# Mode mixing of a spectral token mixer with unpadded 32x32 weights on four diagonal strips of TensorE

## The chip, the cores and the metric

The kernel runs on one NeuronCore of one Trainium2 chip. The metric is the device time of one execution in microseconds (us). Engine names: PE is TensorE (PEld are its weight loads), DVE is VectorE, ACT is ScalarE, POOL is GpSimd, and SP only issues DMAs and waits.

## What is computed

128 sequences of 128 tokens with 256 channels pass through three blocks: a spectral token mixer, a causal attention block and a feed-forward block with block-wise quantised operands. The change lies in the first. There the embedded tokens `x` are taken through a real Fourier transform along the tokens, the first 32 modes are mixed by small complex matrices, and the result is transformed back:

```python
xb = x.reshape(B, T, 8, 32).transpose(0, 2, 1, 3)      # 8 blocks of 32 channels
x_ft = jnp.fft.rfft(xb, axis=2, norm='ortho')
xr, xi = real and imaginary part of x_ft[:, :, :32, :]
out_r = einsum('nmij,bnmj->bnmi', Wr, xr) - einsum('nmij,bnmj->bnmi', Wi, xi)
out_i = einsum('nmij,bnmj->bnmi', Wr, xi) + einsum('nmij,bnmj->bnmi', Wi, xr)
out_r, out_i = softshrink(out_r, 0.01), softshrink(out_i, 0.01)
```

`Wr` and `Wi` hold one 32x32 matrix for each of 8 channel blocks and 32 modes. Everything here is float32.

## The kernel before, in words

The program is a row of stages. Each is a block in which the engines run side by side, and all engines leave a stage together, so nothing of one stage overlaps the next.

**Set-up (lines 181 to 432).** SP and ACT issue the loads of all weights. DVE prepares tables and quantises the feed-forward weights in steps that each wait for the one before (`quantise`, L383); its two large scratch areas `q_y` and `q_p` (L208) lie in the memory of `spectrum`, which the set-up does not need otherwise. PE transposes the quantised weights (L425). ACT makes rounded copies of the two MLP weights, `w1` and `w2` (L298, L299), waits for the last four loads (L300) and is then through. POOL gathers the table rows of the first 32 sequences (L312; the helper `gather` is at L166 to L176): it copies an index column (L170), waits until the gather before the last one has landed, and issues an indirect DMA (L174).

**Embedding (L437 to L530).** For each sequence PE transposes the gathered rows (L499), multiplies them by a table with 65 rows (L506) and applies the Fourier matrix to both halves of the channels (L513). DVE rotates the phases, ACT writes the result into `spectrum[P, 2, 64, 128]`: partition = channel within a half, then half, then mode and real or imaginary part, then sequence. SP stores the embedding.

**Mixing (L537 to L607).** A half of the channels has four blocks of 32 on its 128 partitions. The four 32x32 matrices of a mode stand on the diagonal of a 128x128 tile that is zero elsewhere: `w_r`, `w_i` and `w_n = -w_i`, each [128, 32 modes, 128]. POOL and DVE zero `w_r` and `w_i` (L551, L595), SP then loads 16 blocks into the diagonals for a half (L563), ACT negates `w_i` into `w_n` (L572), and PE begins. For the second half SP waits until PE has done the first one, because the tiles are the same, and loading and negating are done again. PE does a mode in three matmuls (L586, L589, L590): `w_r` on 256 columns (real and imaginary part of 128 sequences), then `w_n` and `w_i` on 128 columns each, added in PSUM. Two modes are a pair and fill one of four PSUM tiles `ps_mix`. DVE clips a pair (L602) and writes the softshrunk result back into `spectrum` (L605).

**Token mixer and later stages.** The next stage (L613 on) begins when DVE has written the last pair: POOL picks modes out of `spectrum` (L680), PE turns and inverts them (L745, L755), DVE adds the residual that SP has loaded (L666, L816). Its MLP, the attention and the feed-forward block follow.

Of the kernel before, what the change touches and what calls it, by code (L numbers as in the profile page):

```python
# [28 lines left out]
P = 128  # L29
# [5 lines left out]
QBLOCK = 16  # L35
# [6 lines left out]
def after(eng, sem, value):  # L42

    if not isinstance(value, int) or value > 0:
        eng.wait_ge(sem, value)
# [31 lines left out]
def tower(nc, a, c, out):  # L77
    B, T = a["x"].shape[1], a["x"].shape[0]
    V, FEAT = a["table"].shape
    D = a["fte_w"].shape[1]  # L80
    M = FEAT // 2
# [4 lines left out]
    HALVES = D // P  # L86
# [7 lines left out]
    with ExitStack() as whole:  # L94
        def sb_in(stack):
            return lambda name, shape, dt=F32: stack.enter_context(nc.sbuf_tensor(name, shape, dt))
# [4 lines left out]
        def sem(name):  # L101
            return whole.enter_context(nc.semaphore(name))
# [51 lines left out]
        spec_stack = ExitStack()  # L154
        spectrum = spec_stack.enter_context(nc.sbuf_tensor("spectrum", [P, HALVES, MC, B], F32))
        feats_stack = ExitStack()
        fb = sb_in(feats_stack)
# [23 lines left out]
        with ExitStack() as ph:  # L181
# [10 lines left out]
            w1 = tb("w1", [P, HALVES, HID])  # L192
            w2 = tb("w2", [P, HIDT, D])
            b1 = tb("b1", [P, HIDT])
# [14 lines left out]
            ps_t = [pb(f"ps_t{i}", [P, 512]) for i in range(4)]  # L209
            ps_b = pb("ps_b", [P, HIDT])  # L210

            loaded_tables, loaded_embed, loaded_rows, loaded_weights = (
# [48 lines left out]
            def _(act):  # L261
# [37 lines left out]
                nc.scalar.copy(w2h[:, :, :], w2[:, :, :]).then_inc(mlp_high, 1)  # L299
                act.wait_ge(loaded_weights, 16 * WEIGHTS)  # L300

            @block.gpsimd
# [234 lines left out]
        with ExitStack() as ph:  # L537
            tb, pb = sb_in(ph), ps_in(ph)
            w_r = tb("w_r", [P, M, P])
            w_i = tb("w_i", [P, M, P])  # L540
            w_n = tb("w_n", [P, M, P])
            clipped = [tb(f"clipped{s}", [P, 2, 2, B]) for s in range(2)]
            ps_mix = [pb(f"ps_mix{s}", [P, 2, 2, B]) for s in range(4)]
            mix_zeroed, mix_loaded, mix_negated = sem("mix_zeroed"), sem("mix_loaded"), sem("mix_negated")
            mix_done, mix_clipped, mix_written = sem("mix_done"), sem("mix_clipped"), sem("mix_written")
            PAIRS = M // 2
            block = ph.enter_context(nc.Block())

            @block.gpsimd
            def _(pool):  # L550
                nc.gpsimd.memset(w_r[:, :, :], 0.0).then_inc(mix_zeroed, 1)  # L551

            @block.sync
            def _(sp):
                for h in range(HALVES):
                    if h == 0:
                        sp.wait_ge(mix_zeroed, 2)
                    else:
                        sp.wait_ge(mix_done, h * PAIRS)
                        sp.wait_ge(mix_negated, h)  # L560
                    for n in range(NB4):
                        for tile, name in ((w_r, "afno_wr"), (w_i, "afno_wi")):
                            sp.dma_start(tile[n * BS:(n + 1) * BS, :, n * BS:(n + 1) * BS],  # L563
                                         a[name][h * NB4 + n, :, :, :]).then_inc(mix_loaded, 16)

            @block.scalar
            def _(act):
                for h in range(HALVES):
                    act.wait_ge(mix_loaded, 16 * 2 * NB4 * (h + 1))
                    if h:  # L570
                        act.wait_ge(mix_done, h * PAIRS)
                    nc.scalar.mul(w_n[:, :, :], w_i[:, :, :], -1.0).then_inc(mix_negated, 1)  # L572

            @block.tensor
            def _(pe):
                for h in range(HALVES):
                    pe.wait_ge(mix_loaded, 16 * 2 * NB4 * (h + 1))
                    pe.wait_ge(mix_negated, h + 1)
                    for q in range(PAIRS):
                        n = h * PAIRS + q  # L580
                        after(pe, mix_written, n - 3)
                        for e in range(2):
                            m = 2 * q + e
                            acc = ps_mix[n % 4]
                            re, im = spectrum[:, h, 2 * m, :], spectrum[:, h, 2 * m + 1, :]
                            nc.tensor.matmul(acc[:, e, :, :].rearrange("p c b -> p (c b)"), w_r[:, m, :],  # L586
                                             spectrum[:, h, 2 * m:2 * m + 2, :].rearrange("p c b -> p (c b)"),
                                             start=True, stop=False, skip_group_check=True)
                            nc.tensor.matmul(acc[:, e, 0, :], w_n[:, m, :], im, start=False, stop=False, skip_group_check=True)  # L589
                            last = nc.tensor.matmul(acc[:, e, 1, :], w_i[:, m, :], re, start=False, stop=True, skip_group_check=True)  # L590
                        last.then_inc(mix_done, 1)

            @block.vector
            def _(dve):
                nc.vector.memset(w_i[:, :, :], 0.0).then_inc(mix_zeroed, 1)  # L595
                for h in range(HALVES):
# [11 lines left out]

# [1035 lines left out]
```

## Time and profile before

| what | value |
|---|---|
| median of 3 runs | 4314.35 us (4314.04 to 4316.25) |
| the profiled execution's own time | 4314.44 us |
| its span, first to last instruction | 4312.7 us |
| PE busy | 3953.4 us (92% of the span) |
| DVE, ACT, POOL busy | 3276.3, 1930.0, 1667.2 us |
| mean granted clock of TensorE | 0.945 |

### The profile page before, as it was taken

The numbers are of one execution on the slowest core, as the hardware profiler recorded it, in microseconds if no ns is written. First come the engines' busy times: TensorE is split into PE (matmuls) and PEld (weight loads), VectorE is DVE, ScalarE is ACT, GpSimd is POOL, SyncE is SP. The second block draws the span as 40 slices with busy tenths as digits, with TensorE's granted clock in tenths as the row PEclk, the third lists the DMA queues.
The fourth block names the chain that finished last, engine by engine and source line by source line (L and its number), as shares of the span: only waits on it lengthen the run. The fifth ranks groups of instructions, "written<-read, shape, count | busy, mean of one in ns | idle before, by whom it ended". The sixth has DMA issues, their size and how long they took to land. (4 is left out here: it accounts for less than half of the span.)

```text
span 4312.7 us, 83570 instructions
## 1 busy us (share of the span) xinstructions
PE 3953.4 (92%) x23492; PEld 2891.5 (67%) x23492; DVE 3276.3 (76%) x6686; ACT 1930.0 (45%) x3604; POOL 1667.2 (39%) x1983
## 2 busy tenths in 40 slices
PE   2999689999999699999999999999979999999999
PEld 1666578888888466666666666666656666666666
DVE  5444467777776577777777777777769999999998
ACT  1222044444444355555555555555544444444444
POOL 5441044444444433333333333333323434344433
PEclk8555799999999899999999999999999999999999
DMA  3221111111111100000000000000011111111111
GB/s 96 62 62 52 27 39 40 39 39 39 39 39 35 46 27 29 29 29 29 29 29 29 29 29 29 29 29 29 28 32 46 45 46 45 46 45 46 45 46 40
DMA packets 191793, 169.26 MB, mean 39 GB/s; under 512 B 36849, under 2 KB 188402, under 8 KB 191474
## 3 DMA queue, kind: packets, MB, share of 16 engines
q1 hardware_dynamic: 181426, 156.06, 11.8%
q10 hardware_dynamic: 6208, 8.20, 0.6%
q0 software_dynamic: 4096, 4.20, 0.5%
q8 instruction: 35, 0.57, 0.1%
q14 instruction: 28, 0.23, 0.0%
HBM read 99.05 MB, written 69.34 MB: 39 GB/s over the span
## 5 line engine op out<-in xcount | busy, mean ns | idle before, releaser
L1451 PE MATMUL ps_gu<-w_gu,ff_xqt 128*128 128x352 f32 x2048 | 641.3, 466 | 0.9 <-ACT ff_xqt L1410 0.9
L1451 PEld LDWEIGHTS ps_gu<-w_gu,ff_xqt 128*128 128x128 f32 x2048 | 380.4, 191 | 203.8 <-issue 3.0
L1020 POOL TENSOR_SCALAR_AFFINE_SELECT at_probs<-at_probs 128x2048 f32<-128x2048 f32 x128 | 256.6, 2005 | 623.2 <-ACT at_probs L1091 623.2
L1107 PE MATMUL ps_tr<-ident,at_stack 128*128 128x128 f32 x3072 | 433.7, 277 | 35.8 <-ACT at_qt L1035 32.2
L1107 PEld LDWEIGHTS ps_tr<-ident,at_stack 128*128 128x128 f32 x3072 | 343.2, 141 | 107.1 <-ACT at_qt L1035 55.3
L1248 DVE TENSOR_REDUCE at_neg_max<-ps_s 128x8 f32<-128x1024 f32 x256 | 313.5, 1225 | 104.6 <-PE ps_s L1164 103.3
L1477 PE MATMUL ps_dn<-w_dn,ff_hqt 128*128 128x256 f32 (+1 forms) x1536 | 379.2, 389 | 1.9 <-ACT ff_hqt L1434 1.9
L723 ACT ACTIVATE hidh<-ps_h,b1g 128x512 fp32r<-128x512 f32 x256 | 176.5, 689 | 415.9 <-PE ps_h L776 415.9
L1477 PEld LDWEIGHTS ps_dn<-w_dn,ff_hqt 128*128 128x128 f32 (+1 forms) x1536 | 281.8, 190 | 98.6 <-issue 42.6
L835 DVE TENSOR_TENSOR hidl<-ps_h,hidh 128x512 fp32r<-128x512 f32 x256 | 175.6, 686 | 216.6 <-ACT ps_h L725 185.1
L789 PE MATMUL ps_y<-w2h,hidh 128*128 128x256 f32 x1024 | 286.5, 280 | 0.7 <-DVE x L849 0.7
L791 PE MATMUL ps_y<-w2h,hidl 128*128 128x256 f32 x1024 | 286.5, 280 | 0.0
L790 PE MATMUL ps_y<-w2l,hidh 128*128 128x256 f32 x1024 | 285.8, 279 | 0.0
L1091 ACT ACTIVATE at_probs<-ps_s 128x1024 f32<-128x1024 f32 x256 | 248.3, 1022 | 57.1 <-PE ps_s L1204 56.9
L1410 ACT ACTIVATE ff_xqt<-ps_xt 128x256 f32<-128x256 f32 x128 | 49.2, 384 | 470.0 <-PE ps_xt L1445 470.0
L1262 DVE CAST at_qmt_diag<-ps_tr 64x512 fp32r<-64x512 f32 x256 | 177.3, 693 | 99.5 <-PE ps_tr L1107 99.4
L774 PE MATMUL ps_h<-x1th,w1h 128*128 128x512 f32 x512 | 215.0, 420 | 39.1 <-DVE hidl L835 37.4
L524 DVE TENSOR_TENSOR rotated<-ps_emb,phase_cs 128x512 f32<-128x512 f32 x128 | 88.6, 692 | 207.5 <-PE ps_emb L506 207.5
L506 PE MATMUL ps_emb<-w_embed,feats_t 65*128 65x512 f32 x256 | 245.3, 1062 | 0.1
L1140 PE MATMUL ps_qk<-wqkv,at_xnt 128*128 128x512 f32 x512 | 244.4, 600 | 0.5 <-ACT at_xnt L1035 0.5
L1035 ACT CAST at_qt<-ps_tr 128x512 fp32r<-128x512 f32 x256 | 137.7, 589 | 214.4 <-PE ps_tr L1107 214.4
L513 PEld LDWEIGHTS ps_dft<-dft,emb 128*128 128x128 f32 x512 | 140.6, 335 | 132.0 <-issue 65.2
(224 smaller groups left out, 9767.5 us busy)
## 6 DMA issues: line engine op xcount, KB each, us to landing
residual<-emb SPq DMA_DIRECT2D x128, 128.0 KB, 1.7
res_in<-residual SPq DMA_DIRECT2D x32, 512.0 KB, 4.3
mixed<-h_out SPq DMA_DIRECT2D x32, 512.0 KB, 3.2
at_h_in<-mixed SPq DMA_DIRECT2D x128, 128.0 KB, 2.0
at_h_again<-mixed SPq DMA_DIRECT2D x128, 128.0 KB, 2.2
attended<-at_h_new SPq DMA_DIRECT2D x128, 128.0 KB, 2.0
ff_h_in<-attended SPq DMA_DIRECT2D x128, 128.0 KB, 2.0
ff_h_again<-attended SPq DMA_DIRECT2D x128, 128.0 KB, 2.1
```

Of the source, the lines that this page charges most:

```text
L506: nc.tensor.matmul(ps_emb[s][:, :], feats_t[s][:, :], w_embed[:, :], start=True, stop=True).then_inc(embedded, 1)
L774: nc.tensor.matmul(ps_h[m % 2][:, :], w1h[:, k, cols], x1th[s][:, k, :], start=(k == 0), stop=False)
L789: nc.tensor.matmul(y_of(b), hidh[m % HS][:, tok], w2h[:, m, :], start=(m == 0 and b % 2 == 0), stop=False, skip_group_check=True)
L790: nc.tensor.matmul(y_of(b), hidh[m % HS][:, tok], w2l[:, m, :], start=False, stop=False, skip_group_check=True)
L791: last = nc.tensor.matmul(y_of(b), hidl[m % HS][:, tok], w2h[:, m, :], start=False, stop=(m == HIDT - 1), skip_group_check=True)
L1020: nc.gpsimd.affine_select(out=probs[s][:, :, :], in_=probs[s][:, :, :], compare_op=ALU.is_ge, fill=0.0, base=0, pattern=[[0, N_HEAD], [1, ...
L1091: nc.scalar.activation(probs[s][:, half, :].rearrange("p h q -> p (h q)"), ps_s[:, half, :].rearrange("p h q -> p (h q)"), ACT.Exp).then_i ...
L1107: last = nc.tensor.transpose(ps_t[:, bank_of(what, n, i, s), k, :], tile, ident[:, :])
L1140: last = nc.tensor.matmul(ps_qk[:, :], xnt[s][:, k, :], wqkv[:, k, 0:2 * D], start=(k == 0), stop=(k == HALVES - 1))
L1248: nc.vector.tensor_reduce(neg_max[:, half], ps_s[:, half, :], AX.X, ALU.max, negate=True).then_inc(at_max, 1)
L1451: last = nc.tensor.matmul(ps_gu[:, n, 0:HALF], xqt[s][:, k, :], w_gu[:, k, n * HALF:(n + 1) * HALF], start=(k == 0), stop=(k == HALVES - 1))
L1477: last = nc.tensor.matmul(ps_dn[:, 0:D], hqt[s][0:w, t, :], w_dn[0:w, t, :], start=(t == 0), stop=(t == FFT_ - 1))
```

## The change

The weights of the mixing are no longer padded. `w_re`, `w_im` and `w_neg` are [128, 2 halves, 32 modes, 32], live from the set-up to the end of the mixing, and hold both halves. ACT issues their four loads in the set-up, behind its last wait there, waits for them and negates once. To make room, the MLP weight `w2` of the set-up moves into the unused rest of the `spectrum` scratch. In the mixing stage POOL, SP and ACT have no work left and DVE zeroes nothing. Each matmul of PE becomes four, one for each block of 32 channels: 32 rows and 32 columns of the array on the diagonal, with 32 partitions of `spectrum` in and 32 partitions of PSUM out.

```diff
+        w_re = xb_("w_re", [P, HALVES, M, BS])
+        w_im = xb_("w_im", [P, HALVES, M, BS])
+        w_neg = xb_("w_neg", [P, HALVES, M, BS])
+        mix_loaded, mix_negated = sem("mix_loaded"), sem("mix_negated")
...
-            w2 = tb("w2", [P, HIDT, D])
...
+            w2 = scratch[:, 2 * NQ * QBLOCK:2 * NQ * QBLOCK + HIDT * D].rearrange("p (k n) -> p k n", n=D)
...
                 act.wait_ge(loaded_weights, 16 * WEIGHTS)
+                for h in range(HALVES):
+                    for tile, name in ((w_re, "afno_wr"), (w_im, "afno_wi")):
+                        act.dma_start(tile[:, h, :, :], a[name][h * NB4:(h + 1) * NB4, :, :, :].rearrange("n j m i -> (n j) m i")
+                                      ).then_inc(mix_loaded, 16)
+                act.wait_ge(mix_loaded, 16 * 2 * HALVES)
+                nc.scalar.mul(w_neg[:, :, :, :], w_im[:, :, :, :], -1.0).then_inc(mix_negated, 1)
...
-            @block.gpsimd
-            def _(pool):
-                nc.gpsimd.memset(w_r[:, :, :], 0.0).then_inc(mix_zeroed, 1)
-
-            @block.sync
-            def _(sp):
-                for h in range(HALVES):
-                    if h == 0:
-                        sp.wait_ge(mix_zeroed, 2)
-                    else:
-                        sp.wait_ge(mix_done, h * PAIRS)
-                        sp.wait_ge(mix_negated, h)
-                    for n in range(NB4):
-                        for tile, name in ((w_r, "afno_wr"), (w_i, "afno_wi")):
-                            sp.dma_start(tile[n * BS:(n + 1) * BS, :, n * BS:(n + 1) * BS],
-                                         a[name][h * NB4 + n, :, :, :]).then_inc(mix_loaded, 16)
-
-            @block.scalar
-            def _(act):
-                for h in range(HALVES):
-                    act.wait_ge(mix_loaded, 16 * 2 * NB4 * (h + 1))
-                    if h:
-                        act.wait_ge(mix_done, h * PAIRS)
-                    nc.scalar.mul(w_n[:, :, :], w_i[:, :, :], -1.0).then_inc(mix_negated, 1)
-
             @block.tensor
             def _(pe):
+                pe.wait_ge(mix_loaded, 16 * 2 * HALVES)
+                pe.wait_ge(mix_negated, 1)
                 for h in range(HALVES):
-                    pe.wait_ge(mix_loaded, 16 * 2 * NB4 * (h + 1))
-                    pe.wait_ge(mix_negated, h + 1)
                     for q in range(PAIRS):
...
                             m = 2 * q + e
-                            re, im = spectrum[:, h, 2 * m, :], spectrum[:, h, 2 * m + 1, :]
-                            nc.tensor.matmul(acc[:, e, :, :].rearrange("p c b -> p (c b)"), w_r[:, m, :],
-                                             spectrum[:, h, 2 * m:2 * m + 2, :].rearrange("p c b -> p (c b)"),
-                                             start=True, stop=False, skip_group_check=True)
-                            nc.tensor.matmul(acc[:, e, 0, :], w_n[:, m, :], im, start=False, stop=False, skip_group_check=True)
-                            last = nc.tensor.matmul(acc[:, e, 1, :], w_i[:, m, :], re, start=False, stop=True, skip_group_check=True)
+                            strips = [slice(j * BS, (j + 1) * BS) for j in range(NB4)]
+                            for r in strips:
+                                nc.tensor.matmul(acc[r, e, :, :].rearrange("p c b -> p (c b)"), w_re[r, h, m, :],
+                                                 spectrum[r, h, 2 * m:2 * m + 2, :].rearrange("p c b -> p (c b)"),
+                                                 start=True, stop=False, skip_group_check=True)
+                            for r in strips:
+                                nc.tensor.matmul(acc[r, e, 0, :], w_neg[r, h, m, :], spectrum[r, h, 2 * m + 1, :],
+                                                 start=False, stop=False, skip_group_check=True)
+                            for r in strips:
+                                last = nc.tensor.matmul(acc[r, e, 1, :], w_im[r, h, m, :], spectrum[r, h, 2 * m, :],
+                                                        start=False, stop=True, skip_group_check=True)
                         last.then_inc(mix_done, 1)
...
             def _(dve):
-                nc.vector.memset(w_i[:, :, :], 0.0).then_inc(mix_zeroed, 1)
```

## Rows read from the trace of the kernel before

**Rows 1.** Timeline of the handover from embedding to mixing: start us, us, instruction

```profile
441.31 1.12 PE L513 MATMUL ps_dft<-dft,emb 128*128 128x64 f32 x4 [0.49 <-DVE emb L528]
442.46 0.37 ACT L485 COPY spectrum<-ps_dft 128x128 f32<-128x128 f32 x1 [1.23 <-PE ps_dft L513]
443.59 3.51 POOL L551 MEMSET w_r<- 128x4096 f32 x1 [91.36 <-POOLq L437]
444.52 3.47 DVE L595 MEMSET w_i<- 128x4096 f32 x1 [3.26 <-PEq L437]
...
457.40 3.62 ACT L572 ACTIVATE w_n<-w_i 128x4096 f32<-128x4096 f32 x1 [14.56 <-DMA w_i<-in_afno_wi]
...
461.16 1.19 PE L586 MATMUL ps_mix<-spectrum,w_r 128*128 128x256 f32 x2 [18.73 <-ACT w_n L572]
```

**Rows 2.** Timeline of the gap between the halves and the modes behind it

```profile
490.67 0.60 PE L586 MATMUL ps_mix<-spectrum,w_r 128*128 128x256 f32 x2
...
504.62 1.19 PE L586 MATMUL ps_mix<-spectrum,w_r 128*128 128x256 f32 x2 [12.91 <-issue]
...
506.45 1.06 PE L586 MATMUL ps_mix<-spectrum,w_r 128*128 128x256 f32 x2
...
508.16 1.06 PE L586 MATMUL ps_mix<-spectrum,w_r 128*128 128x256 f32 x2
...
515.24 0.60 PE L586 MATMUL ps_mix<-spectrum,w_r 128*128 128x256 f32 x2
...
516.12 0.60 PE L586 MATMUL ps_mix<-spectrum,w_r 128*128 128x256 f32 x2
```

**Rows 3.** Timeline of the last pair and the next stage's first instructions

```profile
535.22 0.39 PE L590 MATMUL ps_mix<-spectrum,w_i 128*128 128x128 f32 x2
535.65 0.69 DVE L602 TENSOR_SCALAR clipped<-ps_mix 128x512 f32<-128x512 f32 x1 [0.34 <-PE ps_mix L590]
536.37 0.69 DVE L605 TENSOR_TENSOR spectrum<-ps_mix,clipped 128x512 f32<-128x512 f32 x1
...
539.35 1.14 PE L755 MATMUL ps_x<-modes_t,idft 64*128 64x256 f32 x8 [0.24 <-ACT modes_t L717]
541.27 1.23 DVE L816 TENSOR_TENSOR ps_x<-ps_x,res_in 128x1024 f32<-128x1024 f32 x1 [4.20 <-DMA res_in<-residual]
```

**Rows 4.** Busy by stretch: stretch, its us, PE, PEld, DVE, ACT, POOL busy, granted clock, DMA share, GB/s

```profile
0.00:20.00 20.00, 0.00 (x0) 0.00 (x0) 0.15 (x1) 0.00 (x0) 7.34 (x22) 1.00 0.94 292
...
200.00:300.00 100.00, 100.00 (x266) 61.70 (x265) 42.27 (x76) 20.93 (x75) 43.32 (x76) 0.50 0.21 62
...
463.00:465.00 2.00, 2.00 (x8) 1.82 (x8) 0.05 (x1) 0.00 (x0) 0.00 (x0) 0.50 0.00 0
465.00:467.00 2.00, 2.00 (x13) 1.77 (x13) 1.33 (x2) 0.00 (x0) 0.00 (x0) 0.82 0.00 0
...
511.00:520.00 9.00, 9.00 (x63) 8.46 (x62) 7.08 (x11) 0.00 (x0) 0.00 (x0) 1.00 0.00 1
```

**Rows 5.** Timeline of the last burst of attention's matmuls on 32 columns

```profile
3171.77 1.08 PE L1184 MATMUL ps_o<-at_probs,at_v_aug 128*32 128x128 f32 x32 [0.61 <-DVE at_h_new L1241]
```

**Rows 6.** Line L1184 in the whole span: ns min/median/max, first and last start

```profile
L1184 PE MATMUL ps_o<-at_probs,at_v_aug x4096: 269/273/297, 1467.8 to 3172.6; 128*32 128x128 f32 x196
```

**Rows 7.** Timeline of the set-up: POOL's gathers, ACT's last instruction, the handover

```profile
18.68 0.97 POOL L174 DMA_INDIRECT feats<-in_table,idx  x1 [0.81 <-POOL idx L170]
...
24.10 0.97 POOL L174 DMA_INDIRECT feats<-in_table,idx  x1 [0.81 <-POOL idx L170]
...
33.27 1.88 ACT L299 CAST w2h<-w 128x2048 fp32r<-128x2048 f32 x1
...
38.65 4.92 POOL L174 DMA_INDIRECT feats<-in_table,idx  x1 [0.81 <-POOL idx L170]
...
94.78 0.97 POOL L174 DMA_INDIRECT feats<-in_table,idx  x1 [0.81 <-POOL idx L170]
98.79 0.51 ACT L475 ACTIVATE feats_t<-ident 1x128 f32<-1x128 f32 x2 [63.64 <-PEq L181]
```

More of the change, by code:

```diff
@@ L155, in tower @@
         spectrum = spec_stack.enter_context(nc.sbuf_tensor("spectrum", [P, HALVES, MC, B], F32))
+        mix_stack = ExitStack()
+        xb_ = sb_in(mix_stack)
+        w_re = xb_("w_re", [P, HALVES, M, BS])
+        w_im = xb_("w_im", [P, HALVES, M, BS])
+        w_neg = xb_("w_neg", [P, HALVES, M, BS])
+        mix_loaded, mix_negated = sem("mix_loaded"), sem("mix_negated")
         feats_stack = ExitStack()
@@ L538, in tower @@
             tb, pb = sb_in(ph), ps_in(ph)
-            w_r = tb("w_r", [P, M, P])
-            w_i = tb("w_i", [P, M, P])
-            w_n = tb("w_n", [P, M, P])
             clipped = [tb(f"clipped{s}", [P, 2, 2, B]) for s in range(2)]
             ps_mix = [pb(f"ps_mix{s}", [P, 2, 2, B]) for s in range(4)]
-            mix_zeroed, mix_loaded, mix_negated = sem("mix_zeroed"), sem("mix_loaded"), sem("mix_negated")
             mix_done, mix_clipped, mix_written = sem("mix_done"), sem("mix_clipped"), sem("mix_written")
@@ L581, in _ @@
                         after(pe, mix_written, n - 3)
+                        acc = ps_mix[n % 4]
                         for e in range(2):
                             m = 2 * q + e
-                            acc = ps_mix[n % 4]
-                            re, im = spectrum[:, h, 2 * m, :], spectrum[:, h, 2 * m + 1, :]
-                            nc.tensor.matmul(acc[:, e, :, :].rearrange("p c b -> p (c b)"), w_r[:, m, :],
-                                             spectrum[:, h, 2 * m:2 * m + 2, :].rearrange("p c b -> p (c b)"),
-                                             start=True, stop=False, skip_group_check=True)
-                            nc.tensor.matmul(acc[:, e, 0, :], w_n[:, m, :], im, start=False, stop=False, skip_group_check=True)
-                            last = nc.tensor.matmul(acc[:, e, 1, :], w_i[:, m, :], re, start=False, stop=True, skip_group_check=True)
+                            strips = [slice(j * BS, (j + 1) * BS) for j in range(NB4)]
[9 more added lines that the diff above has]
+                                                        start=False, stop=True, skip_group_check=True)
                         last.then_inc(mix_done, 1)
@@ L607, in _ @@
                                                 ALU.subtract).then_inc(mix_written, 1)
+        mix_stack.close()
         N = B // SEQS
```

## The prediction, written before the changed kernel ran

> **What bounds the kernel now.** The page gives PE 92% of the span, but that is a mean over stages, and the change touches two of them. I therefore read the timeline of the mixing first. Its stage begins at 443.59 with POOL's memset, and PE's first matmul is at 461.16, released by ACT's negation [rows 1]: from 442.43, the end of PE's last embedding matmul, PE does nothing for 18.7 us. The tiles are then loaded and negated again, and PE is idle for 12.9 us before 504.62 [rows 2]. Between these gaps the cadence of L586 tells what a mode costs: 508.16 - 506.45 = 1.71 us in one place, 516.12 - 515.24 = 0.88 us in another [rows 2]. The stretches say why: the granted clock is 0.50 (1.2 GHz) behind each gap and 1.00 (2.4 GHz) a few us later [rows 4]. DVE needs 0.69 + 0.03 + 0.69 = 1.41 us for a pair [rows 3], and PE 1.76 at its best. So PE bounds the mixing, in its gaps and at two speeds, and the stage ends at 536.37 + 0.69 = 537.06 [rows 3].
>
> The row to keep in mind is another one. In the embedding, from 200 to 300 us, PE is busy for 100.00 of 100.00 us, and the clock stays at 0.50 throughout [rows 4]. Its largest matmuls use 65 of the 128 rows of the array; those of the mixing, which brought the clock up twice, use all of it. A PE that is always busy is thus not enough here: it matters how much of the array is at work. The new matmuls use 32x32, and four of them together a quarter of the array's cells.
>
> **Part by part.**
>
> *Start of the mixing.* No memset, load or negation is waited for, so PE may begin when its stage begins. The rows bound that from both sides: POOL's first instruction is at 443.59 and DVE's, held by PE's own arrival, at 444.52 [rows 1]. I take the later and 0.1 for the first weights: 444.6, which is 461.16 - 444.6 = 16.6 us earlier.
>
> *Gap between the halves.* Both halves are loaded. The next mode would have followed 490.67 by 0.88, at 491.55, and came at 504.62: 13.1 us go. The cold modes behind it go too, if the clock had been kept: 504.62 to 508.16 took 3.54 for two modes and the third also ran at 1.71, so the three cost 5.25 instead of 2.64, or 2.6 us.
>
> *A mode on strips.* Three float32 matmuls become twelve. In records: 8 of 256 columns and 16 of 128. The nearest rows are attention's matmuls on 32 columns of the array, in the same source pattern of four tiles in turn. Their last burst has 32 records of 128 columns in 1.08 us behind a wait [rows 5], and one lasts 0.273 [rows 6], so they follow each other by (1.08 - 0.273) / 31 = 0.026 us, where a full matmul of 128 columns takes the array for 0.107 (two take 0.39 with a latency of 0.28, [rows 3]). Hence four run abreast, each with its weight load, and issue keeps up. For a mode that gives 16 x 0.026 + 8 x 0.052 = 0.83 us at 2.4 GHz, against 0.88 before: the same within the error. At 1.2 GHz it doubles to 1.66, against 1.71 before. I take the old cadences, 0.88 and 1.71, since each strip streams the same columns as the whole tile did. No row shows strips that also split the rows of the array. The ends are: below, 0.83 and 1.66; above, no overlap at all, four times as long.
>
> *The clock.* What do 64 modes cost, 56.3 us at 0.88 or 109.4 us at 1.71? The trace has no such matmul. Nearest is the embedding, where PE was always busy on part of the array and the clock never rose [rows 4]. A strip uses less of the array than those 65 rows do, so I take 1.71 throughout. The other end is kept as a rival. The Trainium skill, "TensorE: Matmul & The Clock Gate", section "What's actually happening", speaks against this: the monitor sets the clock by how busy the PE has recently been. By that rule the strips, which leave no gap, would run at 2.4 GHz and the time would be that of rival 1. The embedding row disagrees with the rule read that simply.
>
> *Sum for the mixing.* PE streams from 444.6 to 444.6 + 109.4 = 554.0. Before, it streamed to about 535.22 + 2 x 0.107 = 535.43 and DVE ended 1.63 later, at 537.06. So the stage ends at 555.6: **18.5 us later**. The break-even is (535.43 - 444.6) / 64 = 1.42 us for a mode: the change loses if more than (1.42 - 0.88) / (1.71 - 0.88) = 65% of the modes run at 1.2 GHz.
>
> *Set-up.* ACT is free from 33.27 + 1.88 = 35.15 until 98.79 [rows 7]; four loads of 512 KB and one negation of 3.62 [rows 1] fit into these 63 us many times. The stage ends on POOL, whose last gather is issued at 94.78 [rows 7]. What can hurt is contention, since a gather waits for the one before the last to land. While the first loads ran at 292 GB/s [rows 4], the gathers at 18.68 and 24.10, with one between them, came 2.7 us apart; an undisturbed one takes POOL at least 0.81 + 0.97 = 1.8 us [rows 7]. At 292 GB/s the new 2.1 MB occupy the queues for 7 us, some four gathers, so the upper end is 4 x 0.9 = 3.6 us, and I allow 5. The lower end is 0, because POOL is held there anyway: the gather at 38.65 took 4.92 us [rows 7]. I take +1.0. A gain is excluded, as POOL loses no work. The move of `w2` changes no instruction; it costs nothing. POOL's memset, DVE's memset and SP's loads lay in front of PE only, and are counted above.
>
> *Next stage.* It would begin with the clock at 0.50 instead of 1.00. Its first PE work, 1.14 us for L755, would take up to twice as long, but DVE waits for the residual from DMA until 541.27, 4.20 us [rows 3]. I take +0.6, between 0 and 1.5; the moment at which the clock rises there may shift by 2 us either way.
>
> Total: 4314.44 of the profiled execution + 18.5 + 1.0 + 0.6 = **4334.5**. That execution is 0.09 above the median, and its span 1.7 below its time; I leave both.
>
> **Rivals.**
>
> 1. *The clock rises as before, and the strips run abreast.* For it: the mixing is a stream without a gap, and all four row strips and all four column strips are in use. Against it: the embedding. Then 16.6 + 13.1 + 2.6 = 32.3 us go and 1.0 comes in the set-up: 4314.4 - 31.3 = 4283.1, between 4279 and 4288. This is the case on the other side, decided at the one point where the granted clock leaves 0.50 a few us behind 444.6.
>
> 2. *The strips take turns.* The diagonal strips write the same PSUM tile from different row strips, which attention's do not. For it: no row shows this form. Against it: four streams with their own partitions in and out leave nothing shared in the rows. Each mode would cost 4 x 1.71 = 6.8 us: 3 x 109.4 = 328 us on top, 4663; in pairs, 109 on top, 4444. The Trainium skill, "TensorEngine Tiling (Array Packing)", section "Restrictions and Gotchas", says that different row tiles cannot access the same PSUM bank at the same time. By that rule this rival holds. No run here shows it yet.
>
> 3. *The clock rises for part of the stage only*, or the strips gain a little on a whole tile at 1.2 GHz: any time between the two, say 4310.
>
> **How the numbers follow.** The forecast (clock stays at 1.2 GHz) has 0.58, rival 1 has 0.29, rival 2 has 0.08 and rival 3 has 0.05. The predicted time is the forecast's. Its own range is 4329 to 4341, from the cadence (64 x 0.05 = 3 down), the set-up (4 up) and the next stage (2 either way). Since cases of both signs hold most of the chance, the range that keeps 8 in 10 reaches from rival 1 to the forecast, 4279 to 4342, and leaves out rival 2. A measurement of this kernel tells 0.2%, 8.6 us, from no change. Faster by more than that: rival 1 and part of 3, 0.31. Within: 0.03. Slower: 0.66.
>
> **What the changed profile would show.** Right: a first strip matmul near 444.6; no gap between the halves; modes 1.7 us apart; the granted clock at 0.50 from the embedding through the whole mixing; DVE waiting two of every 3.4 us; a set-up that ends by 104. Wrong: a clock of 1.00 within the mixing and modes 0.9 apart (rival 1); modes 3.4 or 6.8 us apart (rival 2); a handover from the set-up later than 104, or strips that pause where they are not waiting for anything.

## The result, and the profile after

The changed kernel takes **4283.7 us** (median of 4 runs, 4282.7 to 4285.1) where the kernel before, run beside it, takes 4314.2 (4 runs, 4312.6 to 4316.3). The ratio is 0.9929, with a 95% interval from 0.9912 to 0.9946: it is faster by 0.7%. The forecast of 4334.5 was wrong in its sign. Rival 1, the clock rises and the strips run abreast, had given 4283.1.

From the page of the kernel after, the busy shares and the granted clock in 40 slices:

```profile
PE 3945.4 (92%) x24516; PEld 2882.3 (67%) x24644; DVE 3270.8 (76%) x6685; ACT 1925.4 (45%) x3603; POOL 1666.2 (39%) x1982
...
PEclk8555899999999899999999999999999999999999
```

The timeline of the same kernel, from the end of the embedding to the next stage (start us, us, instruction, idle before it and what released it):

```profile
444.81 1.12 PE L525 MATMUL ps_dft<-dft,emb 128*128 128x64 f32 x4 [0.50 <-DVE emb L540]
...
447.30 1.08 PE L570 MATMUL ps_mix<-spectrum,w_re 32*32 32x256 f32 x8 [1.36 <-PEq L449]
...
448.98 1.10 PE L570 MATMUL ps_mix<-spectrum,w_re 32*32 32x256 f32 x8
...
450.68 1.10 PE L570 MATMUL ps_mix<-spectrum,w_re 32*32 32x256 f32 x8
...
501.49 0.62 PE L570 MATMUL ps_mix<-spectrum,w_re 32*32 32x256 f32 x8
...
502.35 0.62 PE L570 MATMUL ps_mix<-spectrum,w_re 32*32 32x256 f32 x8
...
506.80 0.69 DVE L592 TENSOR_TENSOR spectrum<-ps_mix,clipped 128x512 f32<-128x512 f32 x1
...
507.80 1.04 POOL L666 COPY modes<-spectrum 128x512 f32<-128x512 f32 x1 [152.05 <-POOLq L549]
...
511.73 1.23 DVE L802 TENSOR_TENSOR ps_x<-ps_x,res_in 128x1024 f32<-128x1024 f32 x1 [4.24 <-DMA res_in<-residual]
```

And its busy time by stretch (columns as in [rows 4]):

```profile
200.00:300.00 100.00, 100.00 (x264) 61.25 (x263) 41.59 (x75) 20.97 (x74) 44.20 (x76) 0.50 0.20 62
...
448.00:452.00 4.00, 4.00 (x62) 3.05 (x58) 0.98 (x2) 0.00 (x0) 0.00 (x0) 0.50 0.00 0
452.00:453.00 1.00, 1.00 (x20) 0.79 (x16) 0.41 (x1) 0.00 (x0) 0.00 (x0) 0.50 0.06 16
453.00:454.00 1.00, 1.00 (x32) 0.71 (x27) 0.03 (x1) 0.00 (x0) 0.00 (x0) 0.83 0.00 0
...
456.00:480.00 24.00, 24.00 (x673) 19.37 (x669) 19.07 (x28) 0.00 (x0) 0.00 (x0) 1.00 0.01 3
480.00:506.00 26.00, 26.00 (x720) 20.78 (x712) 20.75 (x30) 0.00 (x0) 0.00 (x0) 1.00 0.02 4
```

Read the last view first. PE is busy for the whole of each stretch in the mixing, and the clock, 0.50 (1.2 GHz) at 452, is 1.00 (2.4 GHz) from about 454 to the end of the mixing. So only the first modes are 1.70 us apart (450.68 - 448.98); the others follow each other by 0.86 to 0.87 (502.35 - 501.49), as the whole tiles did by 0.88 [rows 2]. The embedding still runs at 0.50.

**Where the time went.** PE's idle time before the mixing fell from 18.73 us [rows 1] to 1.36: 17.4 less. The gap between the halves (13.1) and the slow modes behind it (2.6) are gone. Against that the embedding is handed over 3.5 us later (next view). The sum is -17.4 - 13.1 - 2.6 + 3.5 = -29.6 us, and the next stage does begin 29.57 earlier: POOL's copy of the modes, L680 before, stood at 537.37 and its counterpart L666 stands at 507.80. The -13.1 and -2.6 can be read from the trace after as one figure: from PE's first mode to that copy it takes 507.80 - 447.30 = 60.50 us where it took 537.37 - 461.16 = 76.21, 15.7 less. DVE still waits 4.24 us for the residual there, as it did [rows 3], so nothing was handed on to the next stage.

The set-up, in the timeline after:

```profile
33.17 0.97 POOL L180 DMA_INDIRECT feats<-in_table,idx  x1 [0.81 <-POOL idx L176]
...
36.15 0.18 POOL L176 COPY idx<-tokens 128x1 int32<-128x1 int32 x1 [2.01 <-DMA feats<-in_table,idx]
...
38.59 1.91 ACT L312 ACTIVATE w_neg<-w_im 128x2048 f32<-128x2048 f32 x1 [3.03 <-DMA w_im<-in_afno_wi]
38.71 3.36 DVE L404 TENSOR_TENSOR spectrum<-rows_gu,q_inv 128x3072 f32<-128x3072 f32 x1
38.80 3.31 POOL L176 COPY idx<-tokens 128x1 int32<-128x1 int32 x1 [0.69 <-DMA feats<-in_table,idx]
...
102.30 0.51 ACT L487 ACTIVATE feats_t<-ident 1x128 f32<-1x128 f32 x2 [61.79 <-PEq L187]
```

While the new loads are under way (ACT's queue issued them at 31 to 32 us), POOL waits 2.01 and then 0.69 us for a gather to land, which it did not before. Its next small copy starts beside DVE's 3.36 us instruction and takes 3.31 instead of 0.18. That hold is not a new cost, though: before, DVE's instructions held POOL's next ones for as long, as these rows of the kernel before and the 4.92 of [rows 7] show.

```profile
43.58 1.70 POOL L170 COPY idx<-tokens 128x1 int32<-128x1 int32 x1
46.09 3.39 POOL L174 DMA_INDIRECT feats<-in_table,idx  x1 [0.81 <-POOL idx L170]
49.49 2.58 POOL L170 COPY idx<-tokens 128x1 int32<-128x1 int32 x1
```

From 17 us to the end of the set-up POOL waits 4.83 us for gathers before and 7.89 after, 3.1 more; what its copies and gather issues take beyond their usual 0.19 and 0.97 sums to 20.9 us before and 21.2 after, about the same. So the 3.5 us by which the handover moves, from 98.79 [rows 7] to 102.30, are nearly all waits for gathers. The two traces compared lie near the extremes: in the nine traces of this case with the loads in the set-up the handover is at 101.02 to 102.72, 101.9 on average, in the five without them at 98.79 to 99.95, 99.3 on average, which makes 2.6 us.

### The profile page after: what moved, and what is told of

Read it like the earlier page. It is cut to its first block and busy times, and to the rows that moved or that the text cites. A ratio compares the mean times of both kernels' runs of the same rounds, so it can differ in the third digit from the quotient of the medians.

```text
span 4283.3 us, 85727 instructions
## 1 busy us (share of the span) xinstructions
PE 3945.4 (92%) x24516; PEld 2882.3 (67%) x24644; DVE 3270.8 (76%) x6685; ACT 1925.4 (45%) x3603; POOL 1666.2 (39%) x1982
## 5 line engine op out<-in xcount | busy, mean ns | idle before, releaser
L518 PE MATMUL ps_emb<-w_embed,feats_t 65*128 65x512 f32 x256 | 245.3, 1062 | 0.1
```

Of the source, the lines that this page charges most:

```text
L518: nc.tensor.matmul(ps_emb[s][:, :], feats_t[s][:, :], w_embed[:, :], start=True, stop=True).then_inc(embedded, 1)
```

## Experiments: what brings the clock up

All edits are against the changed kernel unless said otherwise. Six of them vary only what part of the array a mode occupies; they leave out or change part of the result, and PE is busy without a gap in all six. Each of these six ran once, and so did the one strip further below. In the first two diffs DVE's part is left out: it handles only the partitions that are written.

**Two strips.**

```diff
-                            strips = [slice(j * BS, (j + 1) * BS) for j in range(NB4)]
+                            strips = [slice(j * BS, (j + 1) * BS) for j in range(2)]
```

> The mixing uses only the first two of the four diagonal strips, so half of the channel blocks are left out; DVE handles 64 partitions, in the same time. Each strip streams as many columns as before, so a mode takes as long as with four strips. Theory A (the clock follows how many rows of the array the running matmuls use together; 64 rows are too few, like the 65 of the embedding): granted clock 0.50 through the whole mixing, modes 1.71 us apart, time 4283.7 + about 51 = 4335 us. Theory B (the clock follows whether PE streams without pauses, whatever part of the array; the embedding stays at 0.50 because of its pauses): the clock rises some 6 us into the mixing, modes 0.87 us apart, 4284 us.

**All 128 rows on 32 columns**, as one matmul in the place of four (the two of 128 columns alike):

```diff
-                            for r in strips:
-                                nc.tensor.matmul(acc[r, e, :, :].rearrange("p c b -> p (c b)"), w_re[r, h, m, :],
-                                                 spectrum[r, h, 2 * m:2 * m + 2, :].rearrange("p c b -> p (c b)"),
+                            nc.tensor.matmul(acc[0:32, e, :, :].rearrange("p c b -> p (c b)"), w_re[0:128, h, m, :],
+                                             spectrum[0:128, h, 2 * m:2 * m + 2, :].rearrange("p c b -> p (c b)"),
```

> The mixing does each of its three products as one matmul on all 128 rows and 32 columns of the array, one after the other (the result is that of one block of 32 channels, summed over all rows; the other three are left out; DVE handles 32 partitions). It uses a quarter of the cells, as the four strips do, but without anything side by side. Theory A (rows): all rows are in use, the clock rises, modes 0.87 us apart, 4284 us. Theory C (cells in use decide): 0.50 throughout, modes 1.71 apart, 4335 us; this was what the prediction held, and the changed kernel has spoken against it unless work side by side is counted in another way. Theory B (no pauses): rises, 4284 us.

**32, 65 and 96 rows on 128 columns.** The same with `acc[0:128, ...]` and rows 0:32, 0:65 or 0:96, the weights taken as `w_re[0:32, h, 4 * (m % 8):4 * (m % 8) + 4, :]`.

> The mirror image of the run on 32 columns: each product is one matmul on 32 rows and all 128 columns, with other weights than the mixing wants (four modes' columns at once, the other row strips left out). A quarter of the cells again. Theory A (rows): a quarter of the rows, clock at 0.50 throughout, modes 1.71 us apart, 4335 us. Theory B (no pauses): the clock rises, modes 0.87 apart, 4284 us. Theory C (cells): the same as the run on 32 columns, whatever that is.

> As the run with 32 rows and 128 columns, but with 65 rows, the shape of the embedding's large matmul, streamed without the embedding's pauses (the weights are other than the mixing wants). Theory A (rows): the clock stays at 0.50 as in the embedding, modes 1.71 us apart, 4335 us. Theory B (the embedding's pauses keep its clock down): the clock rises, modes 0.87 us apart, 4284 us.

> Each product of the mixing is one matmul on 96 rows and 128 columns, with other weights than the mixing wants. Theory A: the same clock as three strips side by side; rather rising, modes 0.87 us apart, 4284 us, else 1.71 apart and 4335.

**Three strips**, `range(3)` in the first diff:

> The changed kernel's mixing with three of the four strips (a quarter of the channel blocks is left out, DVE handles 96 partitions). What is open is how the rows of strips side by side count. If they add up (theory A: 4 x 32 brought the clock up, 2 x 32 did not), three strips must fare as one matmul of 96 rows does in the run sent with this one, whether that is 0.50 or 1.00. If instead only all four together count, or the three count otherwise than 96 rows, the two runs differ. I expect the same for both, and rather that the clock rises, as 96 is nearer to 128 than to 65: 4284 us; else 4335.

| a mode on | rows | share of the cells | clock 460 to 500 us | time, us |
|---|---|---|---|---|
| four strips (the change) | 128 | 1/4 | 1.00 | 4283.7 |
| 128 rows x 32 columns | 128 | 1/4 | 1.00 | 4282.8 |
| three strips | 96 | 3/16 | 1.00 | 4284.3 |
| 96 rows x 128 columns | 96 | 3/4 | 1.00 | 4284.3 |
| 65 rows x 128 columns | 65 | 1/2 | 0.50 | 4336.6 |
| two strips | 64 | 1/8 | 0.50 | 4334.7 |
| 32 rows x 128 columns | 32 | 1/4 | 0.50 | 4333.9 |

The stretch from 460 to 500 us of each of the six (columns as in [rows 4]). Two strips:

```profile
460.00:500.00 40.00, 40.00 (x286) 28.99 (x284) 16.24 (x24) 0.00 (x0) 0.00 (x0) 0.50 0.00 1
```

128 rows on 32 columns:

```profile
460.00:500.00 40.00, 40.00 (x279) 30.26 (x278) 31.28 (x47) 0.00 (x0) 0.00 (x0) 1.00 0.00 1
```

65 rows on 128 columns:

```profile
460.00:500.00 40.00, 40.00 (x143) 35.86 (x142) 16.59 (x24) 0.00 (x0) 0.00 (x0) 0.50 0.00 0
```

96 rows on 128 columns:

```profile
460.00:500.00 40.00, 40.00 (x274) 37.64 (x274) 31.60 (x46) 0.00 (x0) 0.00 (x0) 1.00 0.00 1
```

Three strips:

```profile
460.00:500.00 40.00, 40.00 (x834) 31.99 (x831) 31.64 (x47) 0.00 (x0) 0.00 (x0) 1.00 0.01 3
```

32 rows on 128 columns:

```profile
460.00:500.00 40.00, 40.00 (x141) 35.44 (x141) 16.59 (x24) 0.00 (x0) 0.00 (x0) 0.50 0.00 0
```

PE's busy time is the same 40.00 us in all six, so busy time can't be what decides. Nor can the number of cells: a quarter of the array brought the clock up on 128 rows and did not on 32, and half of it on 65 rows did not either. Nor was it something else about the embedding, such as short pauses between its matmuls: the 65 rows kept the clock down in the mixing too, streaming without one. What is left is **how many rows of the array are at work**, and strips that run side by side add up: three strips do what 96 whole rows do, two do what 65 do. The Trainium skill, "TensorE: Matmul & The Clock Gate", section "What's actually happening", lets the clock follow how busy the PE has recently been; if busy is read as the profile's busy time, these rows disagree, as they have the same 40.00 us at both clocks. Between 65 and 96 rows nothing was tried, and the number of rows in use is not told apart from the amount of data that enters by them, as the two grow together here.

One caution about the clock record: of the 32 executions of the kernel before that ran in all, three recorded a mean granted clock of 0.989 or 0.990 instead of about 0.945, at an unchanged 4314.0 to 4314.5 us. Their traces are not kept, and why they differ is open. In the traces used here the instructions' own times bear the clock out: modes 1.70 or 0.87 us apart, and the embedding's records below.

The times of the clock's two cases are close to those that I had worked out: 4334.5 for 0.50 (measured 4333.9 to 4336.6), 4283.1 for the other (4282.8 to 4284.3). How much of that is luck is said below.

## Experiments: does each strip do it by itself?

**One strip four times.** Both the abreast and the take-turns case are priced by a kernel that must take turns: all four strips of a mode are strip 0.

```diff
-                            strips = [slice(j * BS, (j + 1) * BS) for j in range(NB4)]
+                            strips = [slice(0, BS)] * NB4
```

> The changed kernel with all four matmuls of a product on the first strip, so that none can run beside another (three of four channel blocks are left out, DVE handles 32 partitions). Theory A with strips side by side in the changed kernel: here a mode takes four times as long, and 32 rows at a time keep the clock at 0.50: 4 x 1.71 = 6.8 us a mode, 4283.7 + 64 x (6.84 - 0.87) - 2 = about 4664 us. If the time of twelve matmuls lay in something other than the array: modes at 0.87, 4284.

It takes 4662.3 us. Two modes in its timeline:

```profile
474.42 3.62 PE L570 MATMUL ps_mix<-spectrum,w_re 32*32 32x256 f32 x8
...
481.24 3.62 PE L570 MATMUL ps_mix<-spectrum,w_re 32*32 32x256 f32 x8
```

That is 6.82 us for a mode, four times the 1.70 that four different strips take at the same 0.50. In the change all four therefore ran abreast. The Trainium skill, "TensorEngine Tiling (Array Packing)", section "Restrictions and Gotchas", says that different row tiles cannot access the same PSUM bank simultaneously. These strips are such tiles and write one PSUM tile of 2 x 2 x 128 float32, 2 KB a partition; if that is one bank, the measurement disagrees with the sentence as it stands, and it decides. It does so for strips that write partitions of their own; row tiles that write the same partitions were not tried.

**The strips alone.** The small tiles are loaded and negated for each half in the mixing stage, where the kernel before did it.

```diff
-                for h in range(HALVES):
-                    for tile, name in ((w_re, "afno_wr"), (w_im, "afno_wi")):
-                        act.dma_start(tile[:, h, :, :], a[name][h * NB4:(h + 1) * NB4, :, :, :].rearrange("n j m i -> (n j) m i")
-                                      ).then_inc(mix_loaded, 16)
-                act.wait_ge(mix_loaded, 16 * 2 * HALVES)
-                nc.scalar.mul(w_neg[:, :, :, :], w_im[:, :, :, :], -1.0).then_inc(mix_negated, 1)
...
+            @block.sync
+            def _(sp):
+                for h in range(HALVES):
+                    if h:
+                        sp.wait_ge(mix_done, h * PAIRS)
+                        sp.wait_ge(mix_negated, h)
+                    for tile, name in ((w_re, "afno_wr"), (w_im, "afno_wi")):
+                        sp.dma_start(tile[:, h, :, :], a[name][h * NB4:(h + 1) * NB4, :, :, :].rearrange("n j m i -> (n j) m i")
+                                     ).then_inc(mix_loaded, 16)
...
+            @block.scalar
+            def _(act):
+                for h in range(HALVES):
+                    act.wait_ge(mix_loaded, 16 * 2 * (h + 1))
+                    nc.scalar.mul(w_neg[:, h, :, :], w_im[:, h, :, :], -1.0).then_inc(mix_negated, 1)
```

> The strips without the move to the set-up: the unpadded weights are loaded and negated in the mixing stage, for each half apart, the second half when the first one is done, as before. No zeroing. The set-up's end returns to 98.8. Before the first half PE waits for two loads of 512 KB (some 4 us) and a negation of half the size (about 1.0 us) instead of 18.7; between the halves the same 5 to 6 us instead of 12.9. If the whole gain is from the waits and the strips by themselves gain nothing: 4314.2 - (18.7 - 6.5) - (12.9 - 6) = about 4295 us, with modes 0.87 us apart at 2.4 GHz and a clock that falls between the halves or stays, as the gap is short. If strips gained by themselves, modes would be closer together than 0.87.

4299.6 us (6 runs, 4296.3 to 4302.8), 0.9967 of before (0.9955 to 0.9979). PE in its timeline:

```profile
450.97 1.08 PE L580 MATMUL ps_mix<-spectrum,w_re 32*32 32x256 f32 x8 [7.66 <-ACT w_neg L565]
...
478.04 0.62 PE L580 MATMUL ps_mix<-spectrum,w_re 32*32 32x256 f32 x8
478.91 0.62 PE L580 MATMUL ps_mix<-spectrum,w_re 32*32 32x256 f32 x8
...
486.85 1.08 PE L580 MATMUL ps_mix<-spectrum,w_re 32*32 32x256 f32 x8 [6.02 <-issue]
488.53 1.10 PE L580 MATMUL ps_mix<-spectrum,w_re 32*32 32x256 f32 x8
```

Both waits are back, at 7.66 instead of 18.73 us and 6.02 instead of 12.91. Nothing is cleared, a negation takes 1.06 instead of 3.62, and the loads take less too: here SP issues two for a half, where the kernel before issued eight (not 16, as the part on the kernel before has it). For the second half, first the kernel before and then this one, from SP's first load to the negation:

```profile
491.74 0.56 SPq L563 DMA_DIRECT2D w_r<-in_afno_wr  x1
...
500.90 3.62 ACT L572 ACTIVATE w_n<-w_i 128x4096 f32<-128x4096 f32 x1 [39.89 <-DMA w_i<-in_afno_wi]
```

```profile
480.89 0.33 SPq L558 DMA_DIRECT2D w_re<-in_afno_wr  x1
...
485.70 1.06 ACT L565 ACTIVATE w_neg<-w_im 128x1024 f32<-128x1024 f32 x1 [34.88 <-DMA w_im<-in_afno_wi]
```

That is 9.2 us against 4.8, so of the 6.9 us that the second wait lost 4.4 are the loads and 2.6 the negation. Also back is the slow clock behind the second (488.53 - 486.85 = 1.68). A mode at 2.4 GHz costs 0.87 here too. So the strips bring no more than 0.01 us for a mode. Their gain lies in the small tiles: about half comes from shorter waits, the rest (4299.6 - 4283.7 = 16 us) from moving them out of the stage, which small tiles make possible.

## Experiments: the set-up, and the embedding

**The loads moved into the embedding.** If the loads cost the set-up its 3.5 us, they must give them back when they are issued behind it. ACT's loads and negation are taken out of the set-up, as in the diff above; SP loads at the head of its embedding work, and POOL negates behind its last gather.

```diff
+                for h in range(HALVES):
+                    for tile, name in ((w_re, "afno_wr"), (w_im, "afno_wi")):
+                        sp.dma_start(tile[:, h, :, :], a[name][h * NB4:(h + 1) * NB4, :, :, :].rearrange("n j m i -> (n j) m i")
+                                     ).then_inc(mix_loaded, 16)
                 run_steps(sp, B, [(0, store)], 0)
...
                         gather(pool, r * RING + slot, slot)
+                pool.wait_ge(mix_loaded, 16 * 2 * HALVES)
+                nc.gpsimd.tensor_scalar(w_neg[:, :, :, :], w_im[:, :, :, :], -1.0, None, ALU.mult).then_inc(mix_negated, 1)
```

> The changed kernel with the four weight loads moved from the set-up to the head of SP's work in the embedding, and the negation to POOL behind its last gather there. Theory S (the set-up became 3.5 us longer because the new loads delayed gathers, which POOL then met DVE's long operations with): the embedding begins at 98.8 again instead of 102.3, everything else as in the changed kernel, 4280.2 us. Rival (the memory of the weight that moved into the scratch area, or chance between executions, made the set-up longer): begins at 102.3, 4283.7 us. In either case POOL's negation must end before 443, else the mixing starts late.

4282.2 us (5 runs, 4281.8 to 4284.0). Its timeline:

```profile
99.20 0.51 ACT L487 ACTIVATE feats_t<-ident 1x128 f32<-1x128 f32 x2 [63.92 <-PEq L187]
...
107.55 0.18 POOL L176 COPY idx<-tokens 128x1 int32 x1 [3.44 <-DMA feats<-in_table,idx]
```

The handover is back at 99.20, so 3.1 of the 3.5 us were the loads beside the gathers. Most of that is lost again in the embedding, where POOL now waits 3.44 us for a gather: from handover to first mode it takes 446.17 - 99.20 = 346.97 us instead of 447.30 - 102.30 = 345.00. The mixing's end (505.44 for POOL's copy of the modes, where it was 507.80) comes 2.4 us earlier in this trace; the medians are 1.5 apart with ranges that overlap, and the ratios to the kernel before are 0.9928 and 0.9929. So the handover is shown to follow the loads, and a gain in the whole time is not shown.

**The embedding padded to 128 rows.** If rows decide, the embedding's 65-row matmul should run at 2.4 GHz once it is padded with zeros: 63 zero rows in the table and in `feats_t`, which change no sum.

```diff
-        w_embed = sb("w_embed", [FEAT + 1, 2 * D])
+        w_embed = sb("w_embed", [P, 2 * D])
...
+                v.memset(w_embed[FEAT:P, :], 0.0).then_inc(table_zeroed, 1)
...
-            feats_t = [tb(f"feats_t{s}", [FEAT + 1, P]) for s in range(2)]
+            feats_t = [tb(f"feats_t{s}", [P, P]) for s in range(2)]
...
+                for s in range(2):
+                    nc.vector.memset(feats_t[s][FEAT:P, :], 0.0).then_inc(pad_zeroed, 1)
```

(SP's load of the bias row waits for the first memset, ACT's row of ones for the second.)

> The embedding's large matmul, 65 rows until now, is padded with zeros to 128 rows: 63 rows of zeros in its table, zeroed once in the set-up, and in the turned features, zeroed once at the start of the embedding. Columns, order and result are the same. Theory A (rows in use decide the clock): it rises a few us into the embedding; the large matmul and the Fourier matmuls take half as long, PE's streaming goes from 2.35 us of each 2.67 to 1.17, and the period falls to somewhere between 1.4 (streaming and the same waits) and 2.0 us (POOL needs 0.19 + 0.81 + 0.97 = 1.97 us for a gather and has 96 left, a quarter being done in the set-up; averaged over 128 sequences 1.5). I expect 1.6 to 1.9 us a sequence, 100 to 135 us off, 4150 to 4185 us. If the embedding's pauses are what counts: clock at 0.50, 4284 us.

**4145.1 us** (4 runs, 4144.3 to 4150.3), 0.9612 of before (0.9597 to 0.9627): 168 us less than the kernel before and 139 less than the change (137 by the two ratios), more than the 100 to 135 that I had expected. The time of a sequence, (311.43 - 102.72) / 128 = 1.63 us, lies at the lower end of the expected 1.6 to 1.9. The embedding by stretch:

```profile
106.00:110.00 4.00, 4.00 (x15) 2.43 (x14) 2.37 (x5) 0.75 (x3) 2.32 (x4) 0.66 0.20 52
...
114.00:200.00 86.00, 83.06 (x388) 46.16 (x387) 62.12 (x112) 31.49 (x112) 48.47 (x83) 1.00 0.34 100
```

and its costliest group from 90 to 520 us (count, busy us, mean ns):

```profile
L523 PE MATMUL ps_emb<-w_embed,feats_t 128*128 128x512 f32 x256 | 133.8, 605 | 0.1
```

In the changed kernel the same 256 records have 245.3 us, 1062 ns each. The clock rises a few us into the embedding and stays up to its end, and the mixing starts at 311.43 instead of 447.30 (at 0.50 again, behind a wait of 2.13 us). PE is no longer always busy (83.06 of 86.00): it now waits for DVE's `emb` at places (3.2 us in all before the transforms) and for gathers (2.6 us), so it is no longer alone in setting the pace.

**Both together.**

> The embedding padded to 128 rows, and the mixing's weights loaded in the embedding instead of the set-up, together. If the two gains are apart: the padded kernel's 4145.1 less 1.5 to 3.5 us, so 4141.5 to 4143.5. Against it: the embedding has sped up and its gathers, stores and POOL are closer to being its bound (0.34 of the DMA engines' time), so the loads may cost there what they save in the set-up: 4145.

4151.6 us (4 runs, 4149.9 to 4153.3), 0.9620 of before (0.9604 to 0.9636). The 3 us are not to be seen. The kernel before stood 2.1 higher beside these runs, so the ratios are what compares: 0.9620 against 0.9612 is 3.5 us more than the padding alone, with intervals that overlap. A loss is plain in the trace. The timeline at the end of its embedding:

```profile
304.79 4.21 DVE L545 TENSOR_TENSOR emb<-rotated 128x256 f32<-128x256 f32 x1
...
305.05 5.40 POOL L486 TENSOR_SCALAR w_neg<-w_im 128x2048 f32<-128x2048 f32 x1
...
309.06 1.12 PE L530 MATMUL ps_dft<-dft,emb 128*128 128x64 f32 x4 [3.32 <-DVE emb L545]
...
318.82 1.08 PE L577 MATMUL ps_mix<-spectrum,w_re 32*32 32x256 f32 x8 [2.26 <-PEq L446]
```

POOL's negation runs beside DVE's `emb`, which takes 4.21 us where others take 0.42. PE waits 3.32 us for it, and for some 6 us behind the wait it runs at the slow clock (a transform's four records take 1.12 us at 309.06, where behind a wait they take 0.66 at the fast one). The mixing starts at 318.82, 7.4 later than with the padding alone, though its embedding began earlier. One more kernel tests that reading: against the kernel just shown, only the negation moves, from POOL's last place to ACT's.

```diff
-                pool.wait_ge(mix_loaded, 16 * 2 * HALVES)
-                nc.gpsimd.tensor_scalar(w_neg[:, :, :, :], w_im[:, :, :, :], -1.0, None, ALU.mult).then_inc(mix_negated, 1)
...
                 run_steps(act, B, [(0, evacuate_feats), (2, write_spectrum)], 2)
+                act.wait_ge(mix_loaded, 16 * 2 * HALVES)
+                nc.scalar.mul(w_neg[:, :, :, :], w_im[:, :, :, :], -1.0).then_inc(mix_negated, 1)
```

> The previous kernel (padded embedding, loads at the head of SP's embedding work) with one step moved: the negation is ACT's last instruction of the embedding instead of POOL's behind its last gather. In the previous kernel's trace that negation (305.05, 5.40 us) runs beside a DVE instruction of 128x256 that took 4.21 us there and 0.42 elsewhere; PE then waits 3.32 us for it, and the seven modes and transforms behind it run at a granted clock of 0.5. Theory H (POOL's long instruction holds DVE's, and this is most of what that kernel loses): no DVE instruction of over 1 us in the last 20 us of the embedding, no PE wait of 3 us, no cold embedding behind it: the span is 3.3 shorter by the wait and 2 to 3 by the clock, and up to 2 longer because the mixing waits for ACT's 1.9 us of negation: 4146 to 4149 where the previous kernel had 4151.6. Theory G (it is the gathers, which wait for the loads at the head): the gathers are untouched by this edit, so 4151 to 4154.

4146.3 us (5 runs, 4143.6 to 4149.2), 0.9608 of before (0.9595 to 0.9622). Its timeline:

```profile
310.02 1.91 ACT L505 ACTIVATE w_neg<-w_im 128x2048 f32<-128x2048 f32 x1
...
312.38 1.08 PE L577 MATMUL ps_mix<-spectrum,w_re 32*32 32x256 f32 x8 [2.57 <-PEq L446]
```

The 4 us instruction of DVE is gone (none in the embedding is above 0.75), and the mixing starts at 312.38, 6.4 earlier, and 1.0 later than with the padding alone: in the traces the hold was most of the loss. The ratios, 0.9608 against 0.9620 or 5 us, point the same way, but their intervals overlap. Against the padding alone it is neither faster nor slower (ratios 0.9608 and 0.9612, intervals that overlap). The earlier handover is still spent in the embedding, where PE waits 5.5 us for gathers, against 2.6 with the padding alone. The simplest of the three, the padding alone, is the version to keep.

## Why the prediction was wrong

- **What bounds the mixing**: right. Its gaps and the clock set the time; DVE stayed under the modes (19.07 of 24.00 us busy).
- **Start of the mixing**: right, 16.6 us forecast and 17.4 measured. The 0.8 is the wait after the embedding, of which I had kept more than there was.
- **Gap between the halves**: right, 13.1 and 2.6, together 15.7; the traces give 76.21 - 60.50 = 15.7 from the first mode to the next stage.
- **A mode on strips**: right. 0.87 and 1.70 us were measured for 0.88 and 1.71; the rate worked out from attention's bursts [rows 5, 6] carries over to strips that also split the rows. Rival 2 was priced rightly as well (4663, measured 4662.3 when made to take turns) and did not happen.
- **The clock**: this step failed, and with it the sign. It read: "A strip uses less of the array than those 65 rows do, so I take 1.71 throughout." The row behind it [rows 4] was the right one to look at, but it says that 65 rows are not enough, and I read it as an amount of array, in cells. Four diagonal strips have a quarter of the cells and all 128 rows. 128 rows on 32 columns rose as the change did; 32 rows on 128 columns, with the same number of cells, did not. The trace of before held a hint that I noted under rival 1 and gave too little weight: all four row strips are in use. It could not settle the point; a 0.29 for that rival was the wrong side of an open question rather than a wrong price, as its 4283.1 shows.
- **Set-up**: the term was mis-sized, +1.0 taken and +3.5 measured (2.6 between the averages of the traces with and without the loads), inside its bounds of 0 and 5. I had counted the waits for DMA (2.01 + 0.69 = 2.7) as likely to be hidden by the holds of POOL. They were not: POOL was held for about as long as before, 21.2 us against 20.9, and the waits came on top.
- **Next stage**: +0.6 was for a clock of 0.50 at its start. The clock was at 1.00, and the term is 0.
- **Rival 1's sum** is closer to the result than its terms. It has no term for the next stage; its start is 0.8 us too small a gain and its set-up 2.5 too small a loss, so it gave 31.3 us where the trace shows 29.6. That its 4283.1 lies 0.6 from the median is in part luck, as the runs spread from 4282.7 to 4285.1; the same holds for 4334.5, whose sum has these errors too.

## What to carry to other kernels

Before a matmul is made smaller, or when a busy PE sits at 1.2 GHz, count the rows of the array that are in use at once, over all tiles that run side by side; here zero rows were worth 137 to 139 us: they brought the clock up, and a record of the padded matmul took 605 ns instead of 1062. A full PE row in the page of the profile doesn't show which case it is; the granted clock does. Block-diagonal weights on strips gain nothing for each matmul over a zero-filled tile; what they gain is in the loading, clearing and negation that shrink with the tile, and in the room to do these ahead of the stage. When such work is moved under another stage, look for what it delays there (a gather, a short instruction of another engine) before calling it hidden.

## What the runs showed of the hardware that was not expected

- The granted clock went with the rows in use: 1.00 with 96 and 128 rows (whole or as strips), 0.50 with 32, 64 (as two strips) and 65, with PE busy for 40.00 of 40.00 us in each. Rows that held only zeros counted: the embedding's matmul went from 1062 to 605 ns.
- Four 32x32 matmuls on diagonal strips, all writing one PSUM tile, ran fully abreast, each with its weight load: 24 matmul records and 24 loads in 0.87 us.
- DVE and POOL hold each other: a POOL copy of 0.18 us took 3.31 beside DVE's 3.36 us instruction, and a DVE addition of 0.42 us took 4.21 beside POOL's negation of 5.40. The same negation takes ACT 1.91 us, and beside it in the set-up of the changed kernel (38.59) DVE's instruction takes 3.36, as the same one does at 38.29 in the kernel before.
